# ScalarE's order in bodies 2 to 7: weights and diagonals in front of the signs of the tile two ahead

## The edit

In the head bodies alone ScalarE's first half of the signs of tile t + 2 goes from the first place to the place behind the weights and diagonals of tile t - 2 and the second keep0. The second half goes behind edge_weights. No operation is added or removed, and the bodies from 8 on keep their order.

```diff
             def head_body(t, q, u):
-                first_half(t, q, u)
                 keep0(2 * t - 4, t - 2, 0)
                 weigh0(2 * t - 3, t + NT - XB - 2, t - 2, 1)
                 weights(t - 2, q - 1, u)
+                keep0(2 * t - 3, t - 2, 1)
+                first_half(t, q, u)
+                edge_weights(t, u)
                 signs(act, t + 2, q + 1, u, 1)
-                keep0(2 * t - 3, t - 2, 1)
-                edge_weights(t, u)
                 weigh0(2 * t - 2, t - 1, t - 1, 0)
```

## The program it belongs to

```python
h = jnp.maximum(_layernorm(x, axis=-1), 0.0)        # x: 8192 x 256
e = leaky_relu(h @ a[:256] + (h @ a[256:]).T, 0.2)  # 8192 x 8192
U = softmax(where(adj > 0, e, -9e15), axis=1)       # adj: 8192 x 8192, sparse
prop_u = U @ h
rowsum = sum(U * (0.5 * U), axis=1)
feat = soft_threshold(coe[2]*odd + (1 - coe[2])*even, 1e-6)  # odd, even: from h, prop_u, rowsum
pu = U @ feat
out = x + (a gated sum of feat, pu, rowsum and h0)
```

## Where the time went without the edit

| | |
|---|---|
| median of three runs | 1583.56 us |
| the profiled execution, its time | 1581.38 us |
| its span | 1579.7 us |
| mean granted TensorE clock | 0.776 |
| PE busy | 977.1 us (62%) |
| VectorE busy | 938.0 us (59%) |
| ScalarE busy | 864.6 us (55%) |
| GpSimd busy | 589.0 us (37%) |
| L309 signs, 126 of them | 467.0 us, mean 3706 ns |
| DMA busy, of 40 slices in tenths | 6987976778899999999999999932344555556665 |

### One profiled run, no edit

One profiled execution on the slowest core, in us unless ns is written; L12 is line 12 of the kernel. 1 busy time (PEld: TensorE's weight loads), 2 busy tenths in 40 slices (PEclk: granted clock), 3 DMA queues, 4 the chain that ended last, 5 costly groups with the idle time before them and its releaser, 6 DMA issues.

```text
span 1579.7 us, 27679 instructions
## 1 busy us (share of the span) xinstructions
PE 977.1 (62%) x3566; PEld 582.1 (37%) x3630; DVE 938.0 (59%) x5233; ACT 864.6 (55%) x1840; POOL 589.0 (37%) x649
## 2 busy tenths in 40 slices
PE   3445666666766676767677777764365555555665
PEld 3421344333333343333333344332243333333433
DVE  7766455666767877778878888876301212223433
ACT  4663755667777888888878888861211211111111
POOL 1015243343333322222222222225566565555553
PEclk9965786787889988888878777875576677667677
DMA  6987976778899999999999999932344555556665
GB/s 192 356 306 252 362 259 235 291 284 326 313 343 353 374 357 358 360 355 375 368 368 376 357 371 367 370 134 73 121 122 130 145 148 157 158 166 188 196 194 155
DMA packets 152837, 423.14 MB, mean 268 GB/s; under 512 B 31111, under 2 KB 114697, under 8 KB 136406
## 3 DMA queue, kind: packets, MB, share of 16 engines
q1 hardware_dynamic: 122492, 345.66, 59.4%
q0 software_dynamic: 30304, 77.05, 16.4%
HBM read 398.37 MB, written 33.90 MB: 274 GB/s over the span
## 4 chain that ended last, share of the span: by engine, by line
DVE 31%; issue 22%; PE 13%; another core or an unknown queue 12%; DMA 9%; SPq 7%; ACT 3%; DVEq 3%; POOL 1%; ACTq 1%; POOLq 1%
DMA R<-haug_d,IDT 5%; PE TP L321 4%; DVE XHO L1046 2%; SPq L1579 2%; PE ACC L690 2%; PE MISC L967 1%; DMA R<-in_x_dram 1%; DMA R<-sc_d 1%; PE ACC L686 1%; SPq L1580 1%; SPq L1581 1%; ACT SG L309 1%; SPq L1589 1%; SPq L1582 1%
## 5 line engine op out<-in xcount | busy, mean ns | idle before, releaser
L309 ACT ACTIVATE SG<-W,ABOVE 128x4096 bf16<-128x4096 f32 x126 | 467.0, 3706 | 118.1 <-DVE cnt L1029 106.7
L633 POOL DMA_INDIRECT R<-haug_d,IDS x230 | 231.1, 1005 | 677.3 <-issue 677.3
L321 PE MATMUL TP<-SG,FOLD 128*128 128x512 bf16 x948 | 309.5, 470 | 5.4 <-issue 1.9
L677 ACT ACTIVATE DG<-ident,WSR 128x128 f32<-128x128 f32 x230 | 76.4, 392 | 367.7 <-remote 215.4
L1732 DVE SCALAR_TENSOR_TENSOR R<-ACC,SELF,R 128x256 f32<-128x256 f32 x63 | 30.5, 484 | 314.6 <-remote 222.1
L633 POOL DMA_INDIRECT W<-feat_d,IDR x140 | 133.9, 957 | 115.3 <-issue 115.3
L321 PEld LDWEIGHTS TP<-SG,FOLD 128*128 128x128 bf16 x1008 | 119.5, 127 | 122.6 <-issue 68.7
L686 PE MATMUL ACC<-R,DG 128*128 128x256 f32 x446 | 149.4, 480 | 2.1 <-issue 2.0
L685 PE MATMUL ACC<-XHO,ZB 128*128 128x256 bf16 x126 | 40.3, 319 | 163.1 <-issue 98.4
L686 PE MATMUL ACC<-W,DG 128*128 128x256 f32 x274 | 99.7, 506 | 10.6 <-issue 10.4
L686 PEld LDWEIGHTS ACC<-R,DG 128*128 128x128 f32 x446 | 96.3, 233 | 20.3 <-issue 5.2
(11 more groups left out here) (295 smaller groups left out, 2325.7 us busy)
## 6 DMA issues: line engine op xcount, KB each, us to landing
W<-in_adj_dram SPq DMA_DIRECT2D x128, 2048.0 KB, 13.6
haug_d<-R POOLq DMA_DIRECT2D x8, 1056.0 KB, 9.8
HTS<-haug_d SPq DMA_DIRECT2D x64, 132.0 KB
R<-in_x_dram SPq DMA_DIRECT2D x8, 1024.0 KB, 6.7
R<-in_x_dram SPq DMA_DIRECT2D x64, 128.0 KB
R<-in_L_gnn_h_dram SPq DMA_DIRECT2D x64, 128.0 KB
R<-feat_d SPq DMA_DIRECT2D x64, 128.0 KB
out_dram<-R SPq DMA_DIRECT2D x64, 128.0 KB
```

Source lines behind the costliest of these rows:

```text
L309: nc.scalar.activation(SG[:, u, half(h)], W2[:, u, half(h)], ACT.Sign, scale=2.0 ** 100, bias=ABOVE[:], accum_out=DEG[:, u, h:h + 1]).then ...
L321: nc.tensor.matmul(KP[u], FOLD[:, b], SG[:, u, b * FW:(b + 1) * FW], start=False, stop=False)
L633: pool.indirect_dma_start(out=g[:, k, 0:w], out_offset=None, in_=table, in_offset=bass.IndirectOffsetOnAxis(ap=ids[:, k:k + 1], axis=0), * ...
L677: nc.scalar.mul(DG[:, u, k], ident[:], weights[:, k:k + 1])
```

## Measured

The edit cost 1.1% of the run time.

The kernel became slower: 1602.37 us median of ten runs (1598.87 to 1610.1), against 1584.19 us (1580.63 to 1589.54) for the kernel before on the same chip. The ratio is 1.0112, with a 95% interval of 1.0092 to 1.0132. The profiled execution took 1597.38 us, with a span of 1595.7 us and a granted TensorE clock of 0.772 (0.776 before). That clock is a mean over the two levels of 1.2 and 2.4 GHz, and it differs by less than it does among the runs of the changed kernel (0.766 to 0.781).

The account below looks back on a forecast made before the run. The prediction took a chain between VectorE and TensorE, not ScalarE's busy time, to bound the head bodies. It counted no gain and losses of 3.2 us in body 2 and little later, together about 4.5 us: 1588 us, range 1581 to 1595.

Parts of the forecast that it names:

- the weights gain nothing: Head bodies: weights can't start before about 182 us in body 2, as weigh0 waits for its block until 181.21; no gain.
- the fold waits for the late signs: Head, TensorE: first quarter's fold delays the edge spread, 3.2 us in body 2, 0 to 0.9 in body 3.
- the margins of bodies 3 and 4: Edge spread 0 to 0.9 us later in body 3, nothing in body 4; same margins for bodies 5 to 7, 1 us in all.
- the later loads: Adjacency loads started later free DMA engines during gathers and lists; VectorE's gaps of about 1 us close, kernel ends at 1578 us.
- nothing behind the head gives it back: Behind the head: none of the about 4.5 us lost is regained, since each body follows the one before.

## Looking back

### Why the prediction was wrong

I had forecast 1588 us, 0.3% slower, with 1581 to 1595 as the range; it took 1602.37 us against 1584.19 us beside it, a ratio of 1.0112. The direction of the forecast was right, though its largest chance, 0.43, stood on a change within 0.3%. The size was a quarter of what came, and the main cause was not in the sum.

**The main cause.** Small stores landed late behind large loads, and the weights waited for them. With the first half of the signs behind the weights, the adjacency load of that half, which waits for these signs, goes out just in front of the load of the other half. Both, 4 MB together, then stand in SyncE's order ahead of the two 64 KB stores of the transposed blocks of row 0, and keep0 can't write its buffer again until the store of two blocks before has landed. keep0 stands ahead of the weights on ScalarE, and what it makes is used ahead of the weights' spread on TensorE. So a store whose data nobody needed in a hurry held both engines: keep0 waited 49.3 us for stores in bodies 3 to 8 after the change, and 5.6 us before, and in bodies 4 to 8 the weights started 3.6 to 8.0 us behind their maximum, 0.2 to 0.3 us before. (In body 3 the 8.0 us were of another kind: SyncE issued the store late, at 203.84 us, and keep0 went on 2.5 us later.) With the stores issued in front of the loads, and ScalarE's order as changed, the ratio fell from 1.012 to 1.0019 (0.9991 to 1.0046). With ScalarE's order as before and the first half's load alone held back until the signs of both halves were made, the whole loss was there, 1.0118 (1.0078 to 1.0158), though no fold waited. The two together show it from both sides. In bodies 4 to 8 of the changed kernel keep0 went on 13.4 to 14.9 us after the first of the two loads was issued, and with the load held back 13.9 to 15.3 us after it; 4 MB in 14 us are 300 GB/s by my estimate, about the 296 GB/s that the DMA engines moved between 260 and 330 us before the change. So the stores landed about when, at that rate, the loads in front of them would be through. That they wait for these bytes in one queue, and not merely for busy DMA engines, is the reading that fits, and it is not shown: a store through another engine's queue was not tried.

**The order in the queue.** The Trainium skill's page "DMA: Bandwidth & Descriptors", section "Queues, rings and completion order", says that on each DMA engine the descriptors of one queue are consumed in ring order. By that rule a small store issued behind two large loads gets its turn after them. The traces agree: in body 5 the store let keep0 go 8.3 us after its issue behind loads issued over 4.6 us, and 12.8 us after it behind loads issued within 0.8 us. The Trainium skill's page "Perfetto Trace Analysis", section "Per-instruction lifecycle: what the profiler-reported window actually captures", says that the movement of the data lies outside the window that the profile shows for a DMA instruction. It does here: the row of the two stores is 0.91 us long, and only the wait of its reader shows the 8.3 us.

**That the weights gain nothing: right.** In body 2 the weights started at 182.00 us, before at 182.13, both behind the block that weigh0 loads. In body 3 they started 0.9 us behind their maximum (1.9 before), and in every later body farther behind it than before.

**That the fold waits for the late signs: right, and about right in size.** I had forecast that TensorE's edge spread, which VectorE waits for, would start 3.2 us later in body 2, since the fold in front of it waits for the late signs. It started 3.7 us later (194.85 us against 191.16), and VectorE waited 4.12 us for it (0.24 before). The signs were ready when I had said, and the quarter's fold took 1.7 us where I had 1.0. The body grew from 26.9 to 30.2 us, and with the stores in front it still took 29.9; these lengths scatter, as with the first half in its old place body 2 took 25.5 us in one more trace and 24.0 in another. For the bodies behind it I had 0 to 0.9 us in body 3, nothing in body 4, and 1 us for bodies 5 to 7 in all. In the profiled execution beside that of the kernel before they lost 2.9, 2.5, 2.4, 3.2 and 2.6 us, and body 8 lost 5.1 us; in a second trace of the same kernel 1.1, 0.3, -0.5, 3.0, 2.4 and 4.7 us. With the stores in front the seven bodies from 2 on took 163.8 us in the trace, against 162.2 before and 184.2 with the change, so what the bodies behind body 2 lose to the fold itself is small, as I had it, and most of what they lost has the other cause. TensorE's waits for signs, 19.5 us in the head after the change, fell to 6.9 us with the stores in front, so most of them came from weights that were late already.

**The step that failed** is the one that carried the margins of bodies 3 and 4 on to bodies 5 to 7, at 1 us in all, with the fold's wait as the only cost. It held the start of the weights fixed, and put what the moved signs do to SyncE's transfers at nothing without a reason, since I followed only what waits for the signs on TensorE. In its place the weights came up to 8.0 us late, and the wait for the stores made nearly the whole loss: 1.0112 in all, 1.0019 with the stores in front. The signs also release the buffers that SyncE reloads, and SyncE is an in-order queue with other work behind that reload. I did name the later loads, but only as a way in which the kernel could become faster, by leaving the DMA engines free; the gap in the loads was there (DMA moved 220 GB/s from 260 to 330 us, 296 before), but it came from the late weights: with the stores in front, and the loads still behind the late signs, DMA moved 292 GB/s in the same stretch. The slack was in the rows as well. Before the change keep0 waited for a store in body 3 and in body 7, so the store was already the last to arrive there:

```profile
203.50 0.27 ACT L814 COPY R<-TP 128x128 f32<-128x128 f32 x1 [5.14 <-DMA pt_d<-R]
...
295.07 0.27 ACT L814 COPY R<-TP 128x128 f32<-128x128 f32 x1 [0.48 <-DMA pt_d<-R]
```

**That nothing behind the head gives it back: mostly right.** Of the 21 us that the profiled execution had lost by the start of body 9, about 5 came back between 600 and 800 us. Why was not tested; the DMA engines are the busiest part in that stretch, at 97%.

**One trial that misled.** Folding the first quarter behind the edge spread was meant to take out the fold's wait. It did so in body 2 (27.1 us), but gave nothing that the time shows (ratio 1.0139, with 1.0086 to 1.0191), and on top of the stores in front it cost half a per cent (1.0067 against 1.0019). By the traces TensorE came later to the next body's work: VectorE's wait for the moved scores grew from 15.3 to 28.7 us. So the price of the fold's wait, some 3 to 4 us in body 2, rests on traces. The times only bound it: with the stores in front, what is left of the change is a ratio of 1.0019 (0.9991 to 1.0046).

### What to carry to other kernels

When an operation is moved, list everything that its completion releases, above all the reload of its input buffer, and then read what stands behind that reload in the same in-order queue. A small store that frees a buffer needed soon belongs in front of large loads that are needed only later: in the changed kernel that order alone was worth one per cent. A wait that is almost nothing before the change (0.48 us for a store) marks an event with no slack left.

### What the runs showed of the hardware

The time from the issue of a 64 KB store until the engine that waited for it went on was 3.5 us in body 3 before the change, where the last 2 MB load had been issued 7.0 us ahead of it, and 7.0 us in body 7 before, where one load was issued 0.9 us ahead. It was 8.3 us in body 5 after the change, behind two loads issued over 4.6 us, and 12.8 us behind two loads issued within 0.8 us. Counted from the issue of the first of the two loads it was nearly the same in the last two cases, 13.4 and 14.1 us. The closer burst kept VectorE waiting 6.38 us for the weights in body 5, where the changed kernel had 1.86.

A late event need not cost its own length. With the load held back the weights came 7.4 and 8.1 us behind their maximum in bodies 4 and 5, and these bodies were at most 0.5 us longer than before; in body 8 they came 8.5 us behind it, and the body was 4.5 us longer.
